# Third batch's self-attention heads turned and split ahead of the first batch's query mask, and two expert-weight loads issued behind the third batch's first score tiles

### Which function is being tuned?

```python
x = _layernorm(x + attn(x))            # 16 heads of 8, q and k l2-normalised, softmax
x = _layernorm(x + xattn(x, ctx))      # 16 heads of 8, relative positions Er, causal softmax
x = _layernorm(x + ffn(x))             # router picks one of 8 experts per token, gated 128 -> 512 -> 128
```

### What does the change do?

Only `ORDER` is changed. Two things move in it; all other differing lines of the diff are the same steps in the same order, wrapped anew.

1. `A1.qkT.2` moves from behind `A2.st6.1` to right behind `A1.shT1.1`, ahead of `A1.shin1.1`, `B.build.0` and `A2.st2.1` to `A2.st6.1`.
2. `W.u1.0 W.v7.0` move from behind `A2.st12.1` to behind `A1.d1.2`. They are now also behind `A2.xpb.1` in POOL's order, and their pace point is the second score tile of batch 2.

The order of the users of the box `MA` and of the banks of `SA` stays as it was.

```diff
-    A1.d15.1 A1.qkn.2 A2.st0.1 A2.st1.1 A1.shT1.1 A1.shin1.1 B.build.0 A2.st2.1 A2.st3.1 A2.st4.1 A2.st5.1 A2.st6.1
-    A1.qkT.2 A2.st7.1 B.rest.0 A2.pv0.1 A2.pv1.1 A2.st8.1 A2.cx.1 B.sc0.0 A2.nm0.1 A2.st9.1 A2.st10.1 B.tr0.0
-    B.sc1.0 A2.st11.1 A2.st12.1 W.u1.0 W.v7.0 B.sc2.0 A1.qsin.2 B.tr1.0 A2.xpb.1 A2.st13.1 A2.st14.1 A2.k2T.1
-    A2.st15.1 B.sc3.0 B.tr2.0 B.sh0.0 A2.pv2.1 A2.pv3.1 B.sh1.0 A1.d0.2 B.tr3.0 A1.d1.2 A2.nm1.1 A1.d2.2 B.sc4.0
...
+    A1.d15.1 A1.qkn.2 A2.st0.1 A2.st1.1 A1.shT1.1 A1.qkT.2 A1.shin1.1 B.build.0 A2.st2.1 A2.st3.1 A2.st4.1 A2.st5.1
+    A2.st6.1 A2.st7.1 B.rest.0 A2.pv0.1 A2.pv1.1 A2.st8.1 A2.cx.1 B.sc0.0 A2.nm0.1 A2.st9.1 A2.st10.1 B.tr0.0
+    B.sc1.0 A2.st11.1 A2.st12.1 B.sc2.0 A1.qsin.2 B.tr1.0 A2.xpb.1 A2.st13.1 A2.st14.1 A2.k2T.1 A2.st15.1 B.sc3.0
+    B.tr2.0 B.sh0.0 A2.pv2.1 A2.pv3.1 B.sh1.0 A1.d0.2 B.tr3.0 A1.d1.2 W.u1.0 W.v7.0 A2.nm1.1 A1.d2.2 B.sc4.0 B.sh2.0
```

More of the change, by code:

```diff
@@ new lines @@
+    A2.st6.1 A2.st7.1 B.rest.0 A2.pv0.1 A2.pv1.1 A2.st8.1 A2.cx.1 B.sc0.0 A2.nm0.1 A2.st9.1 A2.st10.1 B.tr0.0
+    B.sc1.0 A2.st11.1 A2.st12.1 B.sc2.0 A1.qsin.2 B.tr1.0 A2.xpb.1 A2.st13.1 A2.st14.1 A2.k2T.1 A2.st15.1 B.sc3.0
+    B.tr2.0 B.sh0.0 A2.pv2.1 A2.pv3.1 B.sh1.0 A1.d0.2 B.tr3.0 A1.d1.2 W.u1.0 W.v7.0 A2.nm1.1 A1.d2.2 B.sc4.0 B.sh2.0
+    A2.oT.1 B.sh3.0 A1.d3.2 B.tr4.0 A2.proj.1 A2.ln1.1 B.sc5.0 B.pv0.0 A1.d4.2 A2.x1T.1 A1.d5.2 B.sh4.0 B.nm0.0
+    A2.q2T.1 A1.d6.2 A1.d7.2 B.tr5.0 A1.vcp.2 A1.qkv.3 B.sc6.0 B.sh5.0 A1.d8.2 A1.d9.2 B.tr6.0 A1.qkn.3 B.sc7.0
@@ new lines @@
+    A1.d10.2 B.sh6.0 A1.shT0.2 A1.shin0.2 B.tr7.0 A1.d11.2 A1.d12.2 A2.xpb.2 B.sh7.0 A1.d13.2 A1.d14.2 B.build.1
+    B.pv1.0 A1.d15.2 A2.st0.2 B.nm1.0 A2.st1.2 A2.st2.2 B.ln2.0 B.v.1 A2.st3.2 W.u2.0 A1.shT1.2 A1.shin1.2 B.sc0.1
+    B.rest.1 A2.st4.2 A2.st5.2 A2.pv0.2 A2.st6.2 B.x2T.0 A2.st7.2 B.sc1.1 A2.cx.2 B.lg.0 A2.pv1.2 B.tr0.1 B.sc2.1
+    B.tr1.1 A2.st8.2 A2.st9.2 B.sh0.1 B.rk.0 A1.qkT.3 B.sh1.1 B.sc3.1 B.tr2.1 A2.nm0.2 A2.st10.2 B.sc4.1 A1.qsin.3
+    A2.st11.2 A2.st12.2 B.tr3.1 W.u3.0 A2.k2T.2 W.pk0.0 A2.st13.2 B.sh2.1 W.u4.0 A2.st14.2 B.sh3.1 A2.st15.2 B.tr4.1
@@ new lines @@
+    A2.pv2.2 B.sc5.1 A2.pv3.2 B.sh4.1 B.tr5.1 A2.nm1.2 A1.d0.3 A1.d1.3 A2.oT.2 A1.d2.3 A2.proj.2 A2.ln1.2 B.sc6.1
+    B.sh5.1 B.pv0.1 A1.d3.3 A1.d4.3 A2.x1T.2 B.nm0.1 A2.q2T.2 A1.d5.3 B.tr6.1 A1.d6.3 A1.vcp.3 B.sc7.1 A1.d7.3
+    B.tr7.1 A1.d8.3 B.sh6.1 A1.d9.3 B.sh7.1 A1.d10.3 A1.shT0.3 A1.shin0.3 A1.d11.3 A1.d12.3 B.pv1.1 A1.d13.3
+    A1.d14.3 B.v.2 B.build.2 B.nm1.1 B.rest.2 A1.d15.3 B.sc0.2 B.sc1.2 B.tr0.2 A2.st0.3 B.sc2.2 A2.st1.3 B.tr1.2
+    A2.st2.3 B.sc3.2 B.tr2.2 B.sh0.2 B.sh1.2 B.ln2.1 A2.st3.3 B.tr3.2 A1.shT1.3 A1.shin1.3 A2.st4.3 B.sc4.2 A2.st5.3
@@ L89 @@
+    A2.pv0.3 B.x2T.1 A2.st6.3 A2.st7.3 B.lg.1 B.sh2.2 B.sh3.2 B.tr4.2 A2.st8.3 A2.st9.3 A2.xpb.3 A2.pv1.3 B.rk.1
+    B.sc5.2 A2.st10.3 B.pv0.2 A2.cx.3 A2.nm0.3 B.sh4.2 B.tr5.2 A2.k2T.3 A2.st11.3 A2.st12.3 B.sh5.2 B.sc6.2
     A2.st13.3 A2.st14.3 A2.pv2.3 A2.st15.3 W.v0.0 B.tr6.2 B.sc7.2 W.v1.0 A2.pv3.3 B.nm0.2 B.sh6.2 A2.nm1.3 B.tr7.2
```

### Where does the old version spend its time?

How to read it: one execution, slowest core, us unless ns; L and a number is a source line. 1 busy time by engine, 2 the same in 40 slices (tenths; PEclk the granted TensorE clock), 3 DMA queues, 4 the chain that set the end, 5 groups by cost and what they waited for, 6 DMA issues and landing times.

```text
span 290.7 us, 8050 instructions
## 1 busy us (share of the span) xinstructions
PE 237.0 (82%) x3171; PEld 173.4 (60%) x3171; DVE 201.2 (69%) x579; ACT 140.9 (48%) x326; POOL 91.7 (32%) x128
## 2 busy tenths in 40 slices
PE   6678888667969778998977998977888997999950
PEld 2264334313649565675656756666876586999950
DVE  8469888575437886789897665467636378888880
ACT  6675761334643645775431767524356232544510
POOL 8997254200100011148100011111222020556562
PEclk9999599656797999999999999999599689999995
DMA  2694374055591181248446011745641106669300
GB/s 65 223 395 163 102 194 141 19 129 90 165 255 56 55 153 34 94 131 236 126 106 116 3 40 57 204 113 111 194 164 50 38 19 178 186 165 358 145 7 0
DMA packets 30036, 36.92 MB, mean 127 GB/s; under 512 B 6967, under 2 KB 23333, under 8 KB 29616
## 3 DMA queue, kind: packets, MB, share of 16 engines
q1 hardware_dynamic: 25936, 24.26, 31.7%
q0 software_dynamic: 4064, 12.16, 12.6%
HBM read 25.00 MB, written 11.80 MB: 127 GB/s over the span
## 4 chain that ended last, share of the span: by engine, by line
PE 34%; issue 20%; DVE 17%; POOL 12%; DMA 8%; ACT 5%; SPq 1%; POOLq 1%; ACTq 0%; DVEq 0%
POOL out L783 5%; DVE negm L1089 5%; PE SB L1534 4%; DMA shift_a<-nmT 4%; POOL rs L778 3%; PE SA L1429 3%; PE MB L1350 3%; PE SA L1414 3%; PE MA L1440 3%; PE MA L1350 2%; DVE negm L1168 2%; DMA KS<-parts_a 2%; PE MA L1370 2%; PE SB L1529 2%; PE SB L1553 2%
## 5 line engine op out<-in xcount | busy, mean ns | idle before, releaser
L1089 DVE TENSOR_REDUCE negm<-SA 128x2 bf16<-128x512 f32 x64 | 41.2, 687 | 11.7 <-PE SA L1414 11.4
L856 ACT ACTIVATE P<-SA 128x512 f32<-128x512 f32 x64 | 35.9, 599 | 15.9 <-PE SA L1429 14.6
L1168 DVE TENSOR_REDUCE negm<-MB 128x4 bf16<-128x512 bf16 x32 | 22.0, 687 | 9.0 <-PE MB L1350 8.9
L803 ACT ACTIVATE Sb<-SB 128x512 bf16<-128x512 f32 x22 | 13.1, 597 | 26.8 <-PE SB L1534 26.5
L741 POOL TENSOR_TENSOR rs<-ve,half 128x2 f32<-128x2 f32 (+1 forms) x9 | 6.1, 680 | 61.6 <-DVE ve L1050 61.6
L1440 PE MATMUL MA<-P,V 128*32 128x256 f32 x256 | 18.1, 418 | 0.4 <-ACT qkT L803 0.4
L1529 PE MATMUL SB<-QH,KZ 128*128 128x64 bf16 x320 | 17.0, 196 | 1.2 <-DMA QH<-parts_b 0.7
L894 ACT ACTIVATE P2b<-SB 128x1024 f32<-128x1024 f32 x14 | 14.1, 1022 | 6.9 <-PE SB L1553 6.8
L1553 PE MATMUL SB<-identb,negm 128*128 128x128 bf16 x176 | 15.7, 230 | 2.1 <-DVE negm L1168 1.9
L1414 PE MATMUL SA<-w_sb 96*128 96x256 bf16 x64 | 13.2, 310 | 4.3 <-DVE negm L1089 4.1
L783 POOL DMA_INDIRECT out<-P,token x15 | 15.3, 1018 | 3.8 <-issue 3.1
(11 more groups left out here) (298 smaller groups left out, 584.7 us busy)
## 6 DMA issues: line engine op xcount, KB each, us to landing
sorted_x<-w_sb POOLq DMA_DIRECT2D x4, 1161.0 KB
w_sb<-in_w POOLq DMA_DIRECT2D x8, 512.0 KB, 4.9
w_sb<-in_w POOLq DMA_DIRECT2D x8, 256.0 KB, 3.3
w_sb<-parts_a SPq DMA_DIRECT2D x8, 192.0 KB, 3.9
parts_b<-SpB SPq DMA_DIRECT2D x8, 192.0 KB, 2.6
KZ<-parts_b SPq DMA_DIRECT2D x8, 192.0 KB, 3.6
Z<-parts_b SPq DMA_DIRECT2D x4, 384.0 KB, 5.6
P2b<-in_w SPq DMA_DIRECT2D x3, 512.0 KB
```

The lines of the kernel that those rows point to most:

```text
L856: a.activation(P1[:, grp % 2, kt, 2 * i:2 * i + 2, :].rearrange("p h t -> p (h t)"), SA[:, bank_a("st", b, u), :], ACT.Exp).then_inc(s["ex ...
L1089: v.tensor_reduce(out=negm1[:, hp // 4, qt, :, hp % 4], in_=SA[:, bank_a("d", b, u), :].rearrange("p (g k) -> p g k", g=2), axis=AX.X, op= ...
L1168: v.tensor_reduce(out=negm2[:, qb, :], in_=MBb[:, 0:512].rearrange("p (c k) -> p c k", c=4), axis=AX.X, op=ALU.max, negate=True).then_inc( ...
```

### What were the times without the change?

| | us |
|---|---|
| median of 3 runs | 295.65 |
| lowest and highest | 293.5, 297.48 |
| profiled execution | 292.46 |
| its span | 290.7 |

### What was predicted before the run?

Bound: a transfer chain around batch 2, no engine busy throughout. Earlier `d0.2` -2.1 us, clock -0.6, loss 0.1: -2.6, giving span 288.1, profiled execution 289.9 and median 293.0 us; range 289.5 to 297.0, 8 in 10.

### What happened to the run time?

Run time went down by 1.4%.

The changed kernel took 289.81 us (median, 288.23 to 291.28), the kernel before 296.46 us in the same comparison. The ratio is 0.986 with a 95% interval of 0.981 to 0.991: 1.4% faster, inside the 2% that I called no change and outside the noise. The ratio leaves out the runs that lie over 1.5% above the fastest one of their kernel, so it is nearer to 1 than the quotient of the two medians. Two later comparisons gave 0.983 (0.978 to 0.988) and 0.986 (0.978 to 0.993). The profiled execution has a span of 288.0 us against 290.7.

A forecast was written before the change was run, and what follows sets the result against it.

The forecast's parts named there:

- The wait: PE's idle in front of `d0.2`, waiting for stack `KS`: 2.59 us, predicted to go, with `d0.2` starting at about 84.
- The covers: Idle times said to hide side costs: PE's before `st8` hides 0.5 us, POOL's 7.01 us before its root hides the weights.
- The later point: Sign of a wrong forecast: `d0.2` comes earlier, but SP's load of the next maxima's row stays at 117.92.
- The row: Maxima's row load, now queued on SP behind batch 2's six stores: predicted +0.4 us at `st8`, bounds 0 and 3.9.
- The losing rival: Row waits for the six stores' full landing: `st8` 3.9 us later, +2.0 us in all, 297.7 us; chance 0.12.
- the point of no gain: Rival: row so late that the block ends where the stacks used to land, `st8` at 75.6; 295 to 296, chance 0.2.
- The two edits buy the same idle: Before `d0.2`: either edit alone lands the stacks before PE needs them at 83.62, so together they do not gain twice.
- the heads' step: Moving `A1.qkT.2` earlier: batch 2's q and k split by 68.1, last stack load landed at 79.6, 6.6 us earlier.
- the weights' step: Moving `W.u1.0 W.v7.0` out of the stack loads: by itself the last stack lands at 83.2, ahead of PE at 83.62.
- The clock: PE's half-clock stretch behind 87.72 should not come once the idle is gone: 0.6 us gained, bounded by 0 and 1.2.
- it moves as a whole; I take off 0.1: Behind 91 us the chain of PE, DVE and transfers keeps the lead, losing only 0.1 of the 2.7 us.
- the clock's rival: Later low-clock stretches fall away too, each worth up to 1.2 us; three give -6.3 and 289.4 us; chance 0.07.

The follow-up runs named there:

- row_first: The changed kernel, but SP loads the maxima's row before it issues batch 2's six stores; run once for its trace, 287.74 us.
- row_behind_twice: The changed kernel with four more 192 KB stores between batch 2's six stores and the maxima's row load; run once for its trace, 292.12 us.

### Why was the prediction right, and where it was not?

**The wait.** Right. The split ran from 65.89 to 68.23 (predicted 65.75 to 68.1), the stores left from 66.39 to 69.37 (66.2 to 69.4), the idle in front of `d0.2` is gone. The covers held: values weighed until 71.51 (71.9), POOL's root at 89.06 with 4.84 us of idle ahead of it. The later point that would have shown it wrong moved along: SP's load of the next maxima's row left at 113.50 instead of 117.92. `d0.2` itself came at 81.92, 2.1 us ahead of the 84 predicted; the paragraph on the clock says why.

**The row.** The term was +0.4 us and measured between 0 and 0.2 (row_first). The losing rival, that the row waits for the stores' slow last landing, lost by its price. The last landing came 6.0 us behind the first issue (66.39 to 72.4), as slowly as before (6.2), but I had counted the 6.2 us from 69.7 and so put it at 75.9. That the row waits for the landing is not refuted; with twice the bytes (row_behind_twice) the row was 1.07 us slower, and `st8.1`, less the 0.78 us by which that execution ran late, stood at 74.8, 0.8 us short of the 75.6 us at which I had put the point of no gain. In the changed kernel `st8.1` was 0.31 us earlier than before, since the store of the maxima landed in 6.60 instead of 6.91 us. That much is luck: from this store's issue to the row's it took 5.8 to 6.9 us in the executions with the old order on SP and 6.1 to 7.5 us in those with the new. Whether the stores behind it slow this store by some tenths is open.

**The two edits.** "The two edits buy the same idle" holds for the heads' step, which needs no help. For the weights' step it was wrong by the 0.8 to 1.3 us of wait that stays. The step that failed: I set the stacks' landing at 83.2 against an arrival of PE at 83.62. The landing was about right (10.2 and 10.8 us behind `st8.1`, put at 10.2), but that arrival belonged to an execution with a low clock; at the high clock PE is there 1.2 us earlier (9.4 us behind `st8.1` instead of 10.6). In their new place the weights cost nothing that the trace shows: ahead of `A1.d0.3` the lead is still 5.2 us.

**The clock.** The term that was mis-sized. I read the idle of 2.59 us as the whole wait and added 0.6 us for the clock behind it. In the profiled execution `d0.2` moved by 4.29 us: 0.31 from the row, 10.60 - 9.21 = 1.39 from the block of work that I had taken as fixed, and 2.59 from the idle. Of the 1.39 about 1.2 is the low stretch and 0.2 the order. Behind it the clock gave 0.8 more (5.1 at 91 us), where I had 0.6. The stretch at the low clock ended in a wait for a transfer and so cost nothing before: with the high clock there PE would have been ready 1.2 us earlier and the wait for the stacks, which arrived at 86.17, would have been some 3.8 us. That last was worked out and not profiled. And the high clock between `st8.1` and `d0.2` is not something that the change ensures: both executions of the heads' step alone had the low one.

**Behind 91 us.** The second step that failed: "it moves as a whole; I take off 0.1". The lead of 5.1 us fell to 2.5 at batch 3's stacks, where the whole schedule had moved forward and expert 3's load came 1.1 us deeper into the stores, and to 1.7 to 1.9 by 144 us with a low stretch of clock. The same pattern that the change cures for batch 2 thereby appears for batch 3. Behind that, stretches of low clock at other places than before (149.0 to 155.8 us only after the change, 227.7 to 234.5 only before) moved the difference between +0.6 and -3.0 us, and it ended at -2.7.

The span of 288.1 us that the sum gave and the 288.0 measured agree by luck: these two misses cancel in this execution. The ratio says more: 1.4 to 1.7% or 4 to 5 us, against the forecast's 0.9%. The median of 289.81 us lies in the range (289.5 to 297.0) by 0.3 us only, outside the 291.3 to 294.8 that I had given the forecast itself and next to the 289.4 of the clock's rival. That rival is not shown by it: the mean granted clock of the whole span was 0.909 before, and 0.919, 0.898 and 0.933 in the three profiled executions of the changed kernel, so nothing shows that later low stretches hang on this place.

### What carries over to other kernels?

Read a wait together with the clock of the work ahead of it: where that work ran at the low level, the wait to be removed is longer than the idle in the row. When a schedule is pulled forward by some microseconds, look at the next place of the same pattern and at what is paced by another engine there; a bulk load that used to start at the end of a group of stores may now start in the midst of them, and give back half of the gain. Before a small transfer is put behind a large one in the same queue, count from the stores' first issue to their last landing against the time at which it could be issued anyway: here 768 KB were through just in time, and twice that was not.

### What did the runs show of the hardware?

A load of 4 KB took 1.95 to 2.13 us from issue to use with the DMA engines free or just emptied, and 3.20 us behind ten stores of together 1.5 MB. Batch 3's six stores landed, by the next issue on their queue, 1.75 to 2.04 us after the end of their issue without expert 3's load of 512 KB, 2.04 us with it near their end, and 3.2 to 3.8 us with it in the midst of them (3.73 in the changed kernel). That is of one place: batch 2's six stores took 2.7 to 3.9 us by the same count with no load from POOL's queue near them. With almost equal idle of TensorE (1.67 and 1.70 us) in front of the same work, one execution had a stretch at half clock behind it and the other none, which is worth 1.1 to 1.4 us of the 10. Over a whole run the time moves by 1 to 3% from one execution to the next, as much as the change does or more, and the mean granted clock goes with it: of the kernel before on the last chip the fastest run (290.91 us) had 0.939 and the slowest (299.13 us) 0.890.
